# A stack of eight layers: fused result and residual, norms shared with ScalarE, one factor for a double norm, earlier table loads, reordered local attention

### Which function is being tuned?

```python
def _layernorm(x, axis=-1, eps=1e-05):
    m = jnp.mean(x, axis=axis, keepdims=True)
    v = jnp.var(x, axis=axis, keepdims=True)
    return (x - m) / jnp.sqrt(v + eps)

x = x + _layernorm(_L0_attn_ref(_layernorm(x)))   # delta rule
x = x + _layernorm(_L0_ffn_ref(_layernorm(x)))    # quantizes its input (FP6)
x = x + _layernorm(_L1_attn_ref(_layernorm(x)))
x = x + _layernorm(_L1_ffn_ref(_layernorm(x)))    # two layers of local attention + MLP
x = x + _layernorm(_L2_attn_ref(_layernorm(x)))
x = x + _layernorm(_L2_ffn_ref(_layernorm(x)))    # begins with _rmsnorm(x, g1), then experts
x = x + _layernorm(_L3_attn_ref(_layernorm(x)))
x = x + _layernorm(_L3_ffn_ref(_layernorm(x)))    # quantizes its input (FP4)

# local attention: 8 heads of 64, windows of 64; a query sees its own window and the one before
bk, bv = look_around(bk), look_around(bv)
sim = jnp.einsum('bhwid,bhwjd->bhwij', bq, bk)
mask = (i < j) | (i > j + WINDOW) | (j == -1)
attn = jax.nn.softmax(jnp.where(mask, -big, sim), axis=-1)
out = jnp.einsum('bhwij,bhwjd->bhwid', attn, bv)
```

### What was edited?

- After a sub-layer, `x = y * rstd + x` in one VectorE operation for each slice. The mean that it leaves in is one number for a token, which every later norm takes out again; GpSimd sums these in `x_offset`, and the last sub-layer subtracts the sum. The statistics of the output have buffers of their own.
- Before a sub-layer, ScalarE normalises the last two slices of each sequence (in the two quantizing sub-layers two of the first and all four of the second).
- The layer norm followed by an RMS norm becomes one norm with one factor worked out from the variance.
- A one-element activation at the start of a stage asks for the function table of that stage.
- Local attention: the float32 scores are written before the shift is waited for, 24 multiplies with 64 keys each in place of 16 with 128, and the shift is added last. A memset shrinks.
- A copy in the experts and a filler multiply in the third attention go.

```diff
-        pool.tensor_tensor(b.rs[:, p, :], b.ve[:, p, :], b.neghalf[:, 0:NT],
+        pool.tensor_tensor((b.yrs if post else b.rs)[:, p, :], b.ve[:, p, :], b.neghalf[:, 0:NT],
                            ALU.pow).then_inc(s["post_rstd"] if post else s["pre_rstd"], 1)
...
+    if post:
+        own = Steps(pool, s["offset_ready"])
+        pool.wait_ge(s["post_rstd"], PAIR)
+        own(pool.tensor_tensor((b.offset if first else b.gain)[:], b.ymv[:, :, :, 0], b.yrs[:], ALU.mult))
+        own.settle()
+        if not first:
+            own(pool.tensor_tensor(b.offset[:], b.offset[:], b.gain[:], ALU.add))
+            own.settle()
...
+def neg_mean(dve, b, p):
+    return dve.scalar_tensor_tensor(b.nb[:, p, :], b.mv[:, p, :, 0], -1.0, b.rs[:, p, :], ALU.mult, ALU.mult)
...
-        for j in range(NT):
+        if share[p]:
+            neg_mean(dve, b, p).then_inc(s["nb_ready"], 1)
+        for j in range(NT - share[p]):
             last = dve.tensor_scalar(b.xn[:, p, j, :], x[:, p, j, :], b.mv[:, p, j, 0:1],
                                      b.rs[:, p, j:j + 1], ALU.subtract, ALU.mult)
-        last.then_inc(s["xn_ready"], 1)
...
-def post_norm(dve, step, b, s, y, x=None):
...
+def act_norm(act, b, s, x=None, share=ACT_SHARE):
...
     for p in range(PAIR):
-        dve.wait_ge(s["y_ready"], p + 1)
-        row_stats(dve, step, b, p, lambda j: y[p][:, j * D:(j + 1) * D]).then_inc(s["post_var"], 1)
-    for p in range(PAIR):
-        dve.wait_ge(s["post_rstd"], p + 1)
-        for j in range(NT):
-            step(dve.tensor_scalar(b.yn[:, p, j, :], y[p][:, j * D:(j + 1) * D], b.mv[:, p, j, 0:1],
-                                   b.rs[:, p, j:j + 1], ALU.subtract, ALU.mult))
-    step.settle()
-    for p in range(PAIR):
-        step(dve.tensor_tensor(b.x[:, p, :, :], (b.x if x is None else x)[:, p, :, :], b.yn[:, p, :, :], ALU.add))
+        if share[p]:
+            act.wait_ge(s["nb_ready"], p + 1)
+            for j in range(NT - share[p], NT):
+                last = act.activation(b.xn[:, p, j, :], x[:, p, j, :], ACT.Identity, bias=b.nb[:, p, j:j + 1],
+                                      scale=b.rs[:, p, j:j + 1])
+            last.then_inc(s["xn_act"], 1)
...
+def warm(act, b, func):
+    act.activation(b.warm[:, 0:1], b.neghalf[:, 0:1], func)
...
+def post_apply(dve, step, b, s, y, p, x=None):
+    x = b.x if x is None else x
     dve.wait_ge(s["post_rstd"], p + 1)
     for j in range(NT):
-        step(dve.tensor_scalar(b.yn[:, p, j, :], y[p][:, j * D:(j + 1) * D], b.mv[:, p, j, 0:1],
-                               b.rs[:, p, j:j + 1], ALU.subtract, ALU.mult))
-    step.settle()
-    step(dve.tensor_tensor(b.x[:, p, :, :], b.x[:, p, :, :], b.yn[:, p, :, :], ALU.add))
+        step(dve.scalar_tensor_tensor(b.x[:, p, j, :], y[p][:, j * D:(j + 1) * D], b.yrs[:, p, j:j + 1], x[:, p, j, :],
+                                      ALU.mult, ALU.add))
...
+def transpose_xn(pe, b, s, bank):
+    for p in range(PAIR):
+        for j in range(NT):
+            if j == 0:
+                pe.wait_ge(s["xn_ready"], p + 1)
+            if j == NT - ACT_SHARE[p]:
+                pe.wait_ge(s["xn_act"], p + 1)
+            last = pe.transpose(bank[p][:, j * 128:(j + 1) * 128], b.xn[:, p, j, :], b.ident[:])
+        last.then_inc(s["xT_psum"], 1)
...
     for first, m in enumerate(w.neg_k):
-        keep(m[:], [[0, 2], [-1, 64]], 0, 1, fill=MASKED)
-        keep(m[:], [[0, 2], [1, 64]], 64, -1, fill=MASKED)
-        if first:
-            keep(m[:, 0:64], [[0, 64]], -64, 1, fill=MASKED)
+        keep(m[:, 64:128], [[-1, 64]], 0, 1, fill=MASKED)
+        keep(m[:, 64:128], [[1, 64]], 64, -1, fill=MASKED)
+        keep(m[:, 0:64], [[1, 64]], 0, -1, fill=MASKED)
+        if not first:
+            own.settle()
+            own(pool.tensor_copy(m[64:128, 0:64], w.neg_low[64:128, 0:64]))
...
-            own(pool.memset(v[:], 1.0))
+            own(pool.memset(v[:, :, :, :, HD64:], 1.0))
             own(pool.memset(k[:, :, :, 0:64], 0.0))
             own(pool.memset(k_bf[:, :, :, 0:64], 0.0))
-            own(pool.memset(v_low[0:64, :, 0], 0.0))
+            own.settle()
+            own(pool.memset(v_low[64:128, :, 0], 0.0))
+            own.settle()
...
             def scores(n):
                 j, p = tiles[n]
-                pe.wait_ge(s["q_ready"], n + 1)
-                pe.wait_ge(s["k_ready"], n + 1)
-                pe.wait_ge(s["shiftT_ready"], n + 1)
                 if n:
                     pe.wait_ge(s["p_ready"], 2 * n)
                 for u in range(2):
                     pe.matmul(s_bank[u][:, :].rearrange("k (c q) -> k c q", c=CHUNKS), b.ident_bf[:],
                               w.neg_k[j == 0][:].unsqueeze(1).to_broadcast([128, CHUNKS, 128]),
                               start=True, stop=True, skip_group_check=True)
+                pe.wait_ge(s["q_ready"], n + 1)
+                pe.wait_ge(s["k_ready"], n + 1)
+                for c in range(CHUNKS):
+                    at = 128 * c
+                    for half, here, keys, queries in ((0, 0, j * 128 + 64, slice(0, 128)), (1, 0, j * 128, slice(0, 64)),
+                                                      (1, 64, j * 128 + 128, slice(64, 128))):
+                        for u in range(2):
+                            rows = slice(64 * u, 64 * u + 64)
+                            pe.matmul(s_bank[u][64 * half:64 * half + 64, at + here:at + queries.stop],
+                                      k[rows, p, c, keys:keys + 64], q[rows, n % 2, c, queries], start=False, stop=True,
+                                      skip_group_check=True)
+            def subtract(n):
+                p = tiles[n][1]
+                pe.wait_ge(s["shiftT_ready"], n + 1)
                 for u in range(2):
                     for c in range(CHUNKS):
-                        pe.matmul(s_bank[u][:, c * 128:(c + 1) * 128], w.sel[:, 4 * u + c, :], shiftT[:, p, :],
-                                  start=False, stop=True, skip_group_check=True)
-                for c in range(CHUNKS):
-                    for blk in range(2):
-                        keys, at = j * 128 + 64 * blk, 128 * c + 64 * blk
-                        for u in range(2):
-                            rows = slice(64 * u, 64 * u + 64)
-                            last = pe.matmul(s_bank[u][:, at:at + 64], k[rows, p, c, keys:keys + 128],
-                                             q[rows, n % 2, c, 64 * blk:64 * blk + 64], start=False, stop=True,
-                                             skip_group_check=True)
-                            if (c, blk) == (CHUNKS - 1, 1):
-                                last.then_inc(s["s_ready"], 1)
+                        last = pe.matmul(s_bank[u][:, c * 128:(c + 1) * 128], w.sel[:, 4 * u + c, :], shiftT[:, p, :],
+                                         start=False, stop=True, skip_group_check=True)
+                    last.then_inc(s["s_ready"], 1)
...
+            scores(0)
             turn_shift(0)
             for n in range(T):
-                scores(n)
+                subtract(n)
                 if n + 1 < T:
...
+                if n + 1 < T:
+                    scores(n + 1)
...
+            for p in range(PAIR):
+                pool.wait_ge(s["rms_var"], p + 1)
+                pool.tensor_tensor(rms[:, p, :], rms[:, p, :], b.neghalf[:, 0:NT], ALU.pow).then_inc(s["rms_rstd"], 1)
             pow_rstd(pool, b, s)
...
             step = Steps(dve, s["dve_own"])
-            pre_norm(dve, step, b, s)
-            for p in range(PAIR):
-                dve.wait_ge(s["xn_ready"], p + 1)
-                rms_scale(dve, step, b, p, lambda j: b.xn[:, p, j, :]).then_inc(s["rms_var"], 1)
+            for p in range(PAIR):
+                row_stats(dve, step, b, p, lambda j: b.x[:, p, j, :]).then_inc(s["pre_var"], 1)
+                dve.tensor_scalar(rms[:, p, :], b.mv[:, p, :, 1], 1.0 + RMS_EPS, LN_EPS * RMS_EPS, ALU.mult, ALU.add)\
+                    .then_inc(s["rms_var"], 1)
             for p in range(PAIR):
                 dve.wait_ge(s["rms_rstd"], p + 1)
-                for j in range(NT):
-                    last = dve.tensor_scalar(h[:, p, j, :], b.xn[:, p, j, :], b.rs[:, p, j:j + 1], None, ALU.mult)
+                dve.scalar_tensor_tensor(neg[:, p, :], b.mv[:, p, :, 0], -1.0, rms[:, p, :], ALU.mult, ALU.mult)\
+                    .then_inc(s["neg_ready"], 1)
+                for j in range(NT - ACT_SHARE[p]):
+                    last = dve.tensor_scalar(h[:, p, j, :], b.x[:, p, j, :], b.mv[:, p, j, 0:1], rms[:, p, j:j + 1],
+                                             ALU.subtract, ALU.mult)
                 last.then_inc(s["h_ready"], 1)
+            for p in range(PAIR):
+                dve.wait_ge(s["pre_rstd"], p + 1)
+                neg_mean(dve, b, p).then_inc(s["nb_ready"], 1)
...
-                step(dve.tensor_copy(b.yn[:, p], b.xn[:, p]))
...
```

(76 more changed lines are left out.)

59 lines of the change are left out of this document (30 added, 29 removed).

### What does the profiler show before the change?

How to read it: one execution, slowest core, us unless ns; L and a number is a source line. 1 busy time by engine, 2 the same in 40 slices (tenths; PEclk the granted TensorE clock), 3 DMA queues, 4 the chain that set the end, 5 groups by cost and what they waited for, 6 DMA issues and landing times. The chain is left out here.

```text
span 4165.7 us, 87048 instructions
## 1 busy us (share of the span) xinstructions
PE 3015.8 (72%) x34526; PEld 2091.1 (50%) x34526; DVE 2557.0 (61%) x7026; ACT 1448.0 (35%) x2873; POOL 787.8 (19%) x759
## 2 busy tenths in 40 slices
PE   4567887886547788788554778878856477787885
PEld 3434565654434456565443445656535244565653
DVE  6674565557676456555757745764575764566457
ACT  4134433422404344342240434434224044343421
POOL 3132211101213221110121322121012132111110
PEclk7579999997657899899765889999976588999996
DMA  1011000000001100000000110000000011000000
GB/s 37 6 38 30 14 3 2 14 20 1 7 6 38 30 14 3 2 14 20 1 7 6 40 30 12 3 2 18 16 1 7 6 40 30 11 3 2 19 14 6
DMA packets 65264, 59.65 MB, mean 14 GB/s; under 512 B 16403, under 2 KB 54212, under 8 KB 64838
## 3 DMA queue, kind: packets, MB, share of 16 engines
q1 hardware_dynamic: 63606, 53.24, 4.7%
q10 hardware_dynamic: 1232, 0.61, 0.1%
HBM read 36.29 MB, written 2.10 MB: 9 GB/s over the span
## 5 line engine op out<-in xcount | busy, mean ns | idle before, releaser
L157 POOL TENSOR_TENSOR ln_rstd<-ln_var_eps,neghalf 128x4 f32<-128x4 f32 x128 | 130.1, 1017 | 1223.6 <-DVE ln_var_eps L169 1188.5
L1188 POOL TENSOR_TENSOR l1t_ss<-l1t_ss,neghalf 128x16 f32<-128x16 f32 x64 | 243.7, 3808 | 478.8 <-DVE l1t_ss L1222 478.8
L2103 ACT ACTIVATE l2r_P<-l2r_bank_score 128x512 f32<-128x512 f32 x320 | 173.7, 594 | 176.3 <-PE l2r_bank_score L1825 176.3
L2103 ACT ACTIVATE l2a_P<-l2a_bank_score 128x512 f32<-128x512 f32 x320 | 173.7, 594 | 168.7 <-PE l2a_bank_score L1825 168.7
L1395 PE MATMUL l1t_ring<-l1f_qkv,x_normT 128*128 128x512 f32 x384 | 218.8, 699 | 13.1 <-ACT x_normT L1095 13.1
L1995 DVE CUSTOM_DVE_ANT_0 l2r_masked<-l2r_bank_ring,l2r_neg_wide 128x512 bf16<-128x512 f32 (+1 forms) x256 | 148.7, 622 | 76.7 <-PE l2r_bank_ring L1794 76.4
L1995 DVE CUSTOM_DVE_ANT_0 l2a_masked<-l2a_bank_ring,l2a_neg_wide 128x512 bf16<-128x512 f32 (+1 forms) x256 | 149.0, 622 | 73.9 <-PE l2a_bank_ring L1794 72.6
L1825 PE MATMUL l2a_bank_score<-l2a_q_head,l2a_k_head 32*128 32x128 f32 x2560 | 188.3, 284 | 2.4 <-DMA l2a_q_head<-l2a_shiftT 1.0
L1794 PE MATMUL l2r_bank_ring<-l2r_k_head,l2r_q_head 32*128 32x128 f32 x2432 | 174.6, 286 | 19.9 <-DVE l2r_m L1995 9.8
L1794 PE MATMUL l2a_bank_ring<-l2a_k_head,l2a_q_head 32*128 32x128 f32 x2432 | 176.7, 286 | 16.4 <-DVE l2a_m L1995 7.1
L1825 PE MATMUL l2r_bank_score<-l2r_q_head,l2r_k_head 32*128 32x128 f32 x2560 | 186.0, 282 | 2.6 <-DMA l2r_q_head<-l2r_shiftT 1.2
(11 more groups left out here) (616 smaller groups left out, 7949.6 us busy)
## 6 DMA issues: line engine op xcount, KB each, us to landing
l1t_v_low<-l1t_v SPq DMA_DIRECT2D x112, 130.0 KB, 2.3
l2e_w<-in_L_ffn_w SPq DMA_DIRECT2D x96, 128.0 KB, 2.3
l1f_qkv<-in_L_ffn_wqkv SPq DMA_DIRECT2D x8, 768.0 KB, 4.5
l1f_tables<-in_l_tables SPq DMA_DIRECT2D x8, 512.0 KB, 6.0
l1f_w<-in_L_ffn_w SPq DMA_DIRECT2D x8, 341.0 KB
x_in<-in_L_attn_hidden_states SPq DMA_DIRECT2D x10, 256.0 KB, 3.5
l1f_wo<-in_L_ffn_wo SPq DMA_DIRECT2D x8, 256.0 KB, 4.8
l2a_q_head<-l2a_shiftT SPq DMA_DIRECT2D x128, 2.0 KB
```

Source lines behind the costliest of these rows:

```text
L157: pool.tensor_tensor(b.rs[:, p, :], b.ve[:, p, :], b.neghalf[:, 0:NT], ALU.pow).then_inc(s["post_rstd"] if post else s["pre_rstd"], 1)
L1188: pool.tensor_tensor(ss[:, n % 2], ss[:, n % 2], b.neghalf[:, 0:2 * H8], ALU.pow).then_inc(s["rn_ready"], 1)
L2103: act.activation(self.P[:, use % self.P_RING].rearrange("k h q -> k (h q)"), self.score_bank(h, g)[:, :], ACT.Exp, scale=self.scale).then_ ...
```

### What were the times without the change?

| | |
|---|---|
| median time of 3 runs | 4181.39 us (4177.72 to 4183.64) |
| profiled execution, its own time | 4167.43 us |
| its span | 4165.7 us |
| TensorE busy | 3015.8 us (72%) |
| VectorE busy | 2557.0 us (61%) |
| ScalarE busy | 1448.0 us (35%) |
| GpSimd busy | 787.8 us (19%) |
| mean granted TensorE clock | 0.827 of full |

### What was expected?

VectorE was taken to set the end at each of eight stage boundaries a pass, and TensorE's order of work to limit local attention. Terms summed to 34 us a pass, 137 in all: 4181 becomes 4045 us, between 3985 and 4100.

### What happened to the run time?

The kernel now needs 4.6% less time.

The changed kernel takes 3991.24 us (median of 4 runs, 3980.28 to 3998.57) where the kernel before takes 4182.52 us (median of 4 runs). The ratio is 0.9538, with a 95% interval of 0.9507 to 0.9570: 191 us, or 48 us a pass.

A forecast was written before the change was run, and what follows sets the result against it.

The forecast's parts named there:

- Result and residual: At eight stage boundaries, fused post-norm saves 1.2 us each, 9.6; deferred means cost about 2.4; net 7 us a pass.
- Shared norms: Pre-norm slices shared with ScalarE: five boundaries feed TensorE 0.8 us earlier, two quantized ones 1.3; 6.6 us a pass.
- Double norm: Between first slices of x_norm and l2r_h lie 5.6 us; one factor removes nearly all, 5.5 us a pass.
- Tables: Function table loads of 1.28 us, about nine a pass, four counted as on the path: 5 us a pass.
- Local attention: Sixteen tiles a pass: 24 half-width score multiplies, issued earlier, save 0.6 us a tile, mostly cheaper weight loads: 10 us.
- The strongest way to end slower: In local attention 24 multiplies at the old pace add 64 us; new hand-overs cancel the boundary savings: 4245 us.
- The forecast's sign: Likeliest error, in local attention: 0 to 1.5 us a tile moves the total by -38 to +58 us.

### Why the time fell by 191 us and the forecast said 137

The forecast was 4045 us, with a range of 3985 to 4100. The measured 3991.24 us is inside it, near its lower end. Its bounding argument was that VectorE sets the end at each boundary and TensorE inside local attention. The gains lie at these two places: 19.3 us a pass in the gaps between stages (from a stage's last multiply to the first transpose of the next) and 21.5 us inside the two local attention layers, of 42.4 us a pass between the two profiled executions. The total was helped by luck: the term for the table loads was 5 us a pass too high, and it hid part of what local attention lacked.

The main cause of the outcome is a pair of about equal size. First, the chain of VectorE at the boundaries became shorter: result and residual in one operation, norms shared with ScalarE and one factor for the double norm took the gaps from 119.9 to 100.6 us a pass. Second, the score multiplies of local attention became cheaper: with the old 16 wide multiplies put back into the changed kernel, they took 2.00 us again in place of 1.16, a tile 11.75 us in place of 10.91, and the kernel 4037.11 us in place of 3991.24.

The terms, in us a pass:

| step of the forecast | forecast | shown |
|---|---|---|
| one operation for result and residual, less the subtraction at the end of a pass | 7 | about 8.5; put back alone, 10.7 |
| norms ahead of a sub-layer shared with ScalarE | 6.6 | 5.4 in the gaps, some given back later |
| one factor for the double norm | 5.5 | 5.3 in the gap, 0.3 inside the stage |
| table loads off the path | 5 | 0 |
| local attention | 10 | 21.5 |

- **Result and residual: right, a little too small.** With the norms ahead of a sub-layer all on VectorE, what is left of the gain at seven of the eight boundaries is 7.4 us a pass. In it the last boundary, where the summed means are subtracted, is half a microsecond longer than before. An estimated 1.2 us comes on top at the eighth, ahead of the double norm, where the groups are the same. With two operations put back and the subtraction left out, the gaps grew by 10.7 us a pass and the kernel took 4016.77 us. So the worth of this step depends on whether the norms are shared, by about 2 us a pass; no run took both back.
- **Shared norms: right in kind, a little too large.** A slice takes 0.48 us on ScalarE and 0.30 on VectorE, so half of the slices is likely too large a share for ScalarE where nothing quantizes; no run tried a smaller one. With all slices back on VectorE the gaps grew by 5.8 us a pass (5.4 of them at the eight boundaries), the kernel took 4002.99 us, and L1 attention got the 0.38 us back that it had lost to the sharing.
- **Double norm: right.** The forecast counted the 5.6 us to the first slice of the second norm and took 5.5. That gap fell from 14.88 to 7.84 us; about 1.2 us of it is the fused residual and 0.5 the sharing, which leaves 5.3. On average the stage behind it became 2.4 us shorter too, but 2.1 of that is a single pass of the kernel before, which took 130.9 us with TensorE at 1.2 GHz for 25 us of it, where the other three took 122.2 to 122.6. No run did this part alone, so the split is read from the traces.
- **Tables: this step failed.** It counted four of nine loads of 1.28 us as lying on the path. With the early activations left out, the kernel took 3971.52 us, no longer than with them. The step took a load's duration for its cost without looking at who waited for ScalarE at that moment. The loads followed other work of ScalarE directly in that kernel, and no gap between stages grew by more than 0.25 us. That they were hidden behind other engines is the reading of this; no run followed each load. The Trainium skill, "ScalarE: Activation LUTs", section "What ACT_TABLE_LOAD costs", gives 1283 ns for a load and about 2.66 us for a whole switch with its drain. The traces agree on 1283 ns for each load but not on the switch: where the next activation was ready, only 1.31 us lay between the end of one activation and the start of the next, load included. The kernel as a whole paid neither figure.
- **Local attention: the place was right, the size was half.** The step said that moving the multiplies gives little by itself and that the gain comes from cheaper weight loads, 0.6 us a tile; the tile fell by 1.04 us at the full clock. The multiplies gave 0.84 of it. The other 0.2 goes with a shorter wait for the shift, 0.36 us in place of 0.56 in most tiles. With mask, multiplies and shift put back behind the wait, that wait was still 0.36 us, the tile 10.92 us and the kernel 3993.20 us, so the order isn't its cause; what is stays open. The order as a whole gave nothing on balance. TensorE was at 1.2 GHz for 45 us a pass of the two layers with the new order and for 37 with the old one, and what the order gives at an equal clock stays open too. The changed kernel's first local layer also gained from two things that the step left out. One is the memset, next. The other is the clock: it was at its lower level for 24 us of that layer in place of 28, on average over the passes, and one tile took 16.0 us in two of the four passes before. In the second layer it went the other way, 21 us in place of 16.
- **The memset: missed.** The forecast spoke of it nowhere. In the kernel before, GpSimd's 3.56 us memset ran beside VectorE's norm at the start of the first local layer, whose eight slices took 5.47 to 6.84 us there and 2.36 to 2.61 elsewhere. Put back alone, it stretched two slices from 1.09 to 3.55 us and the layer by 2.05 us, and the kernel took 4002.94 us. The row that shows it stood in the trace of the kernel before; the forecast was worked out from another boundary. The Trainium skill, "SBUF — State Buffer", section "Who interferes with whom", says that VectorE's `tensor_scalar` can enter a mode that needs the port pair it shares with GpSimd, and that whichever comes second waits for the whole instruction. The trace agrees: the slices ended 0.15 us behind the memset.
- **The strongest way to end slower** assumed that 24 multiplies keep the pace of the 16, 1.0 us more a tile. The pace did not stay. A multiply of the old form comes twice in the trace (x32 for 16), and its records took 2.00 / 32 = 0.063 us each; those of the new form took 1.16 / 48 = 0.024 us. The weight load of a record fell from 188 to 135 ns. The old form used half the rows of the array and all its columns. The new form loads half the columns, and that could also leave room for others beside it. No run separates these two, so that the weight loads are what became cheaper is read from the records; the run with the old multiplies shows that their form is the cause. The Trainium skill, "TensorE: Matmul & The Clock Gate", section "LDWEIGHTS (loading the stationary operand)", says that a load's time goes by its columns, 1.2 of them a nanosecond. By that, 128 columns take an estimated 107 ns and 64 take 53. The traces agree roughly, with a pair of records (two heads in different rows) every 112 ns before and every 48 ns after.
- **Not forecast at all.** The copy taken out of the experts and the filler multiply taken out of the third attention (L3) had no term. The experts went from 93.87 to 95.06 us and the L3 attention from 52.97 to 51.50 us. No run puts either back, and the granted clock differs in both.
- **The forecast's sign.** A saving of 0 us a tile would add 38 us to the time and one of 1.5 us would take 58 us off; the text has it the other way round.

Added up, the terms shown are 41 us a pass where the forecast had 34. The table loads took 5 away and the shared norms 1.2; local attention gave 11.5 more and the fused residual 1.5. Of the 11.5, the multiplies are 2.6: with the old ones the two layers were 12.6 us a pass longer, not 10. The memset is 2 to 3. The rest is the shorter wait for the shift, the first and last tiles of a layer and the clock, and is read from the traces alone. Between the medians lie 48 us a pass and not 42.4; the difference is in which executions were profiled, and it is not traced to any step.

### What carries over to other kernels?

Price a table load, a memset or a norm by who waits for it at that moment: early table loads gave nothing that the total shows, while a memset on an engine that nobody waited for held up the norm that TensorE was waiting for. Compare the same instruction group at all its places, since 5.47 us for eight slices at one boundary and 2.36 to 2.61 at the others points at the collision before any run. Where small float32 multiplies are bound by their weight loads, more of them with fewer stationary columns can be faster: 24 of 64 columns took 1.16 us and 16 of 128 took 2.00 us.

### What did the runs show of the hardware?

The same L0 attention code took from 106.88 to 111.04 us a pass, depending on the kernel around it. That is the granted clock. The windows of the four passes of that stage in the changed kernel (busy time of PE, PEld, DVE, ACT, POOL, then the granted clock, DMA share and GB/s):

```profile
34.25:144.04 109.79, 77.50 (x1050) 64.74 (x1050) 65.12 (x173) 44.49 (x119) 24.65 (x22) 0.66 0.01 1
1022.40:1133.21 110.81, 78.39 (x1050) 64.97 (x1050) 65.05 (x173) 44.61 (x119) 25.34 (x22) 0.64 0.01 1
2015.45:2126.97 111.52, 78.55 (x1050) 65.07 (x1050) 65.15 (x173) 44.61 (x119) 23.84 (x22) 0.64 0.01 1
3008.13:3119.84 111.71, 78.81 (x1050) 65.11 (x1050) 65.16 (x173) 44.71 (x119) 23.77 (x22) 0.64 0.01 1
```

and in the kernel with the old score multiplies:

```profile
34.04:138.62 104.58, 71.71 (x1050) 59.06 (x1050) 64.39 (x168) 44.50 (x119) 23.78 (x21) 0.72 0.01 1
1026.80:1133.67 106.87, 73.59 (x1050) 60.72 (x1050) 64.92 (x173) 44.50 (x119) 23.76 (x22) 0.69 0.01 1
2029.29:2140.71 111.42, 78.44 (x1050) 64.99 (x1050) 65.14 (x173) 44.60 (x119) 23.87 (x22) 0.65 0.01 1
3034.25:3138.91 104.66, 71.72 (x1050) 59.02 (x1050) 64.40 (x168) 44.49 (x119) 24.80 (x21) 0.70 0.01 1
```

The instructions of TensorE are the same 1,050 in all eight. Where the granted clock averages 0.70 to 0.72 the stage takes 104.6 us, and where it averages 0.64 it takes 110.8 to 111.7. TensorE runs at 1.2 GHz for 58 to 81 us of this stage and at 2.4 GHz for the rest, with stretches that begin at other points in each pass. Three or four microseconds a pass, 15 us in all, can come or go in this way without any cause in the code that was changed. Terms of that size are therefore read above from the gaps and the tile spacing, and not from the totals. In the changed kernel, each gap but the one at the end of a pass repeats within 0.2 us; that one moves by 0.6 us, and one tile in each layer takes 12.6 us in place of 10.9.
